# Split halves for the first weights' products with the convolved batch

## The chip, the cores and the metric

The kernel runs on one core of one Trainium2 chip. The metric is the device time of one execution in microseconds (us). Lower is better. A median of several runs is given, and beside it one execution that was profiled.

## The reference

Eight batches `x[b]` of 1024 rows by 128 columns pass through two graph networks that share one 1024 by 1024 adjacency matrix. What matters here is the first network:

```python
h = relu(layernorm(x))
h = relu(adj @ (h @ Wg0 + bg0))       # first graph convolution
h = relu(adj @ (h @ Wg1 + bg1))       # second graph convolution
for p in 1..4:                        # windows of p rows, LSTM of p steps,
    h[last row of each window] = lstm_p(windows of h)
x = x + h
```

The second network normalises `relu(layernorm(x))` with the adjacency's degrees, convolves it, multiplies by two more weights with a batch norm behind each, and adds the result to `x`.

## The kernel before

**Periods.** The batches go through a pipeline of periods. In period j four batches are in work at once: batch j is in front (its two graph convolutions), batch j-1 is in its LSTM, batch j-2 has ended its LSTM (its sum, its layer norm and the features of the second network are made), and batch j-3 is at the back (second network's convolution and hidden layer). The front batch is called "batch b" in this document. Periods 4 to 6 are a loop; the others are written out.

**Steps.** A period has 14 steps, one for each step of the LSTM. Steps 0 to 6 are those of windows of one and two rows, steps 7 to 9 the three steps of windows of three rows, steps 10 to 13 those of windows of four. In a step TensorE multiplies the state (`step`, L1169), from step 8 on also the recurrent state of the step before; ScalarE takes the four gates from the banks (`gates`, L574) and the tanh of the cell (L579); VectorE makes the cell (L835, L837, L840) and the new state (L851) and splits it into a rounded half and a rest (L731, L733), which the next step's products need. Other batches' work is put between the steps by hand: every engine has its own written order (`stage`), runs it strictly in that order, and waits on semaphores.

**Split halves.** A float32 product runs on TensorE in two instructions of its own. Most products of this kernel are instead made of rounded operands (type fp32r): each operand is held as a rounded half (hi) and a rest (lo), and `product` (L1162) issues three matmuls, hi by hi, hi by lo and lo by hi.

**The work around the change.** From the second batch on (b = 1 to 7) the first convolution comes ahead of the weights: `adj @ h` is made first, in two banks `acc[0]` and `acc[1]` of 512 columns (chunks 0 and 1), and then multiplied by Wg0 (`weighted` of TensorE, L1232 to L1239), as a plain float32 product. The order around it is:

- step 6 and 7, TensorE: the convolution into `acc[0]`, then the hi half of `acc[1]`.
- step 7, VectorE, behind its splitting of the state (`rec_lo`): for batch b-2 `features` and `features_lo` (L906 to L920) write `norm`, `f_hi` and `f_lo`.
- step 7, ScalarE, behind the gates of step 7: `convolved(front, 0)` (L597) copies `acc[0]` to `feat`.
- step 8, TensorE, behind the products of step 8: `weighted(front, 0)`, then the y_lo part of the convolution into `acc[1]` (8 matmuls of L1242), then step 9.
- step 8, ScalarE, behind the gates of step 8: `weighted_features(front, 0)` (L601), `convolved(front, 1)` (L597), then the gates of step 9.
- step 8, VectorE: the cell and state of step 8, then `weighted(front, 0)` (L898); for batch 1 alone `inverse_roots` (L805).
- step 9, TensorE: the second weights' products (L1228), hidden products of batch b-3 (batch 3 on; L1165 to L1167 with agg_hi), `weighted(front, 1)`, more hidden products; then step 10, which waits for the state that VectorE splits in step 9 (`state_lo`, L733).

Of the kernel before, what the change touches and what calls it, by code (L numbers as in the profile page):

```python
# [5 lines left out]
ALU = mybir.AluOpType  # L6
ACT = mybir.ActivationFunctionType
AX = mybir.AxisListType.X
F32 = mybir.dt.float32
F32R = mybir.dt.float32r  # L10

P = 128
B, T, D, H = 8, 1024, 128, 128
F = 256
NT = T // P
CH = 512
NC = T // CH
# [154 lines left out]
def wait_past(eng, sem, value):  # L172

    if isinstance(value, int) and value <= 0:
        return
    eng.wait_ge(sem, value)
# [7 lines left out]
def program(nc, x, adj_t, adj_rows, wg0, wg1, bg0, bg1, wih_t, whh_t, bih_t, bhh_t, w1_t, b1_t, g1_t, be1_t,  # L184
# [3 lines left out]
    with ExitStack() as ctx:  # L188
        def sem(name):
            return ctx.enter_context(nc.semaphore(name))  # L190
# [3 lines left out]
        at = [base]  # L194

        def place(name, shape, dt=F32):
            n = 4
            for s in shape[1:]:
                n *= s
            t = nc.alloc_sbuf_tensor_at(name, shape, dt, offset=at[0])  # L200
            at[0] += (n + 31) // 32 * 32
            return t
# [23 lines left out]
        cell = place("cell", [P, GW])  # L226
        cell_tanh = place("cell_tanh", [P, GW])
        xa = place("xa", [P, HELD, NT, D])
        norm = place("norm", [P, NT, D])
        hid_over_h2 = nc.alloc_sbuf_tensor_at("hidden_over_h2", [P, 4, CH], F32, offset=at[0])  # L230
        feat = place("feat", [P, T])
        h2 = place("h2", [P, TW])
        unsplit = place("unsplit", [P, T])
        hid_over_y = nc.alloc_sbuf_tensor_at("hidden_over_y", [P, 4, CH], F32, offset=at[0])
        y_hi = place("y_hi", [P, NT, H], F32R)
# [14 lines left out]
        dinv_row = place("dinv_row", [P, T])  # L250
        ident = place("ident", [P, P])
        ones = place("ones", [P, P])
        wg = place("wg", [P, 2, H])
        bg = place("bg", [P, 2, H])
        w1_hi = place("w1_hi", [P, F], F32R)
        w1_lo = place("w1_lo", [P, F], F32R)
# [63 lines left out]
        acc, small = [[pair[:, c * CH:(c + 1) * CH] for c in range(NC)] for pair in bank_pairs]  # L320
# [27 lines left out]
        def turn(g):  # L348
# [28 lines left out]
            [sem(f"{name}{which}") for which in range(2)]  # L377
            for name in ("ln_stats", "ln_moments", "ln_veps", "ln_rstd"))
        ln_done = sem("ln_done")
        w1_hi_set, w1_split = sem("w1_hi_set"), sem("w1_split")  # L380
        ln_scaled, norm_t, feat0 = sem("ln_scaled"), sem("norm_t"), sem("feat0")
        y_ps, y_summed, y_hi_set, y_lo_set = sem("y_ps"), sem("y_summed"), sem("y_hi_set"), sem("y_lo_set")
# [155 lines left out]
        def _(act):  # L538
# [42 lines left out]
            def half(buffer, c):  # L581
                return buffer[:, c * CH:(c + 1) * CH]
# [10 lines left out]
            def convolved(g, c):  # L593

                act.wait_ge(adj0_done, g.count(NC, c + 1))
                wait_past(act, y_ps, g.count(2 * NC, 0))
                act.activation(half(feat, c), acc[c][:, :], ACT.Identity).then_inc(feat0, 1)  # L597

            def weighted_features(g, c):
                act.wait_ge(y_summed, g.count(2 * NC, product_turn(g, 0, c)))  # L600
# [127 lines left out]
        def _(dve):  # L728
# [33 lines left out]
            def first_norm(g):  # L762
                dve.wait_ge(ln_rstd[0], g.count(1, 1))
                if g.loop is None and g.base == 1:
                    dve.wait_ge(norm_t, NC)
                for c in range(NC):
                    normalise(g, 0, slice(c * TPC, (c + 1) * TPC), rstd[:, 0, :]).then_inc(ln_done, 1)
# [114 lines left out]
            def norm_source(g, c):  # L882
# [7 lines left out]
                                         in1=y_hi[:, tiles, :].bitcast(F32), op0=ALU.max,  # L890
                                         op1=ALU.subtract).then_inc(y_lo_set, 1)

            def weighted(g, c):

                dve.wait_ge(y_ps, g.count(2 * NC, product_turn(g, 0, c)))
                if g.loop is None and g.base == 1:
                    dve.wait_ge(sums_ready, c + 1)
                dve.scalar_tensor_tensor(out=half(feat, c), in0=half(sums_row, c), scalar=first_bias[:, 0:1],  # L898
                                         in1=small[c][:, :], op0=ALU.mult, op1=ALU.add).then_inc(y_summed, 1)
# [16 lines left out]
            def features_lo(g, tiles, part):  # L916
                dve.wait_ge(f_hi_set, g.count(1, part))
                dve.scalar_tensor_tensor(out=f_lo[:, tiles, :], in0=norm[:, tiles, :], scalar=0.0,
                                         in1=f_hi[:, tiles, :].bitcast(F32), op0=ALU.max,
                                         op1=ALU.subtract).then_inc(f_lo_set, 1)  # L920
# [56 lines left out]
            def split_weight(n):  # L977
                hi, lo, staged, _source = weight_parts[n]
                dve.wait_ge(w_hi_ready, n + 1)
                dve.tensor_tensor(lo, staged, hi.bitcast(F32), ALU.subtract).then_inc(w_lo_ready, 1)  # L980
# [22 lines left out]
            def first_period(g):  # L1003
                ln_moments_of(g, 0, arriving=x_first_in)
                first_centred(g)
                first_source(g, 0)
                first_source(g, 1)
                split_adjacency(range(NT))
                dve.wait_ge(second_consts_in, 16 * (SECOND_CONSTS - FIRST_CONSTS))
                source(g, 1, 0)  # L1010
                source(g, 1, 1)
                dve.wait_ge(x_second_in, 16)
                ln_moments_of(Graph(1), 0)
                dve.wait_ge(consts_in, 16 * (CONSTS - SECOND_CONSTS))
                split(w1_stage, w1_hi[:, :], w1_lo[:, :], w1_hi_set, 1, w1_split)
                dve.tensor_tensor(bias[:, :], bias_in[:, 0, :], bias_in[:, 1, :], ALU.add).then_inc(consts_made, 1)
                for n in range(FIRST_WEIGHTS):
                    split_weight(n)
                first_norm(Graph(1))
                diagonal()  # L1020
                own_rests()
                first_split(g)
# [13 lines left out]
            def stage(coming, front, lstm, ended, back, late):  # L1036
# [6 lines left out]
                for k in range(NS):  # L1043
# [32 lines left out]
                        features(ended, slice(0, NT), 1)  # L1076
                    if k == (7 if front is not None else 9) and ended is not None and not alone:
                        features_lo(ended, slice(0, NT), 1)
                    if front is not None and k == 8:
                        weighted(front, 0)  # L1080
                        if second:
                            inverse_roots()
                    if front is not None and k == 9:
# [77 lines left out]
        def _(pe):  # L1161
            def product(bank, left, right, first=True, last=True):  # L1162

                (a_hi, a_lo), (b_hi, b_lo) = left, right
                pe.matmul(bank, a_hi, b_hi, start=first, stop=False)  # L1165
                pe.matmul(bank, a_hi, b_lo, start=False, stop=False)  # L1166
                return pe.matmul(bank, a_lo, b_hi, start=False, stop=last)  # L1167
# [64 lines left out]
            def weighted(g, c):  # L1232
                pe.wait_ge(feat0, g.count(NC, c + 1))
                wait_past(pe, y_summed, g.count(2 * NC, product_turn(g, 1, c) - 2 * NC))
                if g.loop is None and g.base == 1:
                    pe.wait_ge(sums_ready, c + 1)
                if c == 0:
                    wait_past(pe, hid_set, g.count(4, 4 - 4 * 4))
                pe.matmul(small[c][:, :], wg[:, 0, :], feat[:, c * CH:(c + 1) * CH], start=True, stop=True).then_inc(y_ps, 1)  # L1239

            def aggregate(bank, c, part, n, right, first=False, last=False):
                return pe.matmul(bank[:, :], part[:, n, :], right[:, n, c * CH:(c + 1) * CH], start=first, stop=last)  # L1242
# [342 lines left out]
```

## Time and profile before

| | us |
|---|---|
| median of 3 runs | 674.63 |
| lowest and highest run | 671.2, 674.83 |
| the profiled execution | 672.53 |
| its span, first to last instruction | 670.7 |
| TensorE busy | 636.1 (95%) |
| VectorE busy | 502.4 (75%) |
| ScalarE busy | 333.3 (50%) |

The profiled execution lies 2.1 us under the median, and 1.83 us of it are outside the span. Matmul records overlap each other, since a matmul starts before the one ahead has drained; what one costs in a full stream is the distance from start to start. In the rows, PE is TensorE, PEld its weight loads, DVE VectorE, ACT ScalarE.

### The profile page before, as it was taken

The page shows a single profiled execution, that of the slowest core. Times are in us where ns is not written, and L with a number is a line of the kernel's source. Part 1 is how long each engine was busy: PE and PEld are TensorE (multiplying, and loading weights), DVE is VectorE, ACT ScalarE, POOL GpSimd, SP SyncE. Part 2 cuts the span into 40 slices and gives each one's busy share as a digit, 9 for nine tenths or more (in the row PEclk, how much of TensorE's full clock was granted, in tenths as well). Part 3 has the DMA queues.
Part 4 walks back from the last instruction along what each step waited for, and adds up shares of the span by engine and source line. Part 5 has one row for each costly group of instructions (what it writes and reads, how often), then busy time and mean ns, then how long its engine had stood idle before and what let it go on. Part 6 is the DMA issues. An engine that isn't in the chain of part 4 may idle for free.

```text
span 670.7 us, 11439 instructions
## 1 busy us (share of the span) xinstructions
PE 636.1 (95%) x3746; PEld 552.6 (82%) x3746; DVE 502.4 (75%) x1351; ACT 333.3 (50%) x751; POOL 44.7 (7%) x61
## 2 busy tenths in 40 slices
PE   8989988989999999999999999999999989989995
PEld 7668787868998899889988899889988979878443
DVE  6887776777678777868787787777786577778675
ACT  5676445453453536354554454444535465432925
POOL 2501010011001000101010100110010001010000
PEclk9999999999999999999999999999999999999998
DMA  8940000010001100010000100010000000002606
GB/s 296 314 194 1 1 1 32 1 33 0 12 21 33 64 0 32 21 55 22 0 0 22 40 0 0 0 63 1 1 0 1 1 1 0 1 1 79 267 0 251
DMA packets 15339, 31.30 MB, mean 47 GB/s; under 512 B 2496, under 2 KB 3392, under 8 KB 15296
## 3 DMA queue, kind: packets, MB, share of 16 engines
q1 hardware_dynamic: 14864, 30.57, 12.5%
q8 instruction: 23, 0.38, 0.2%
q10 hardware_dynamic: 432, 0.20, 0.1%
q14 instruction: 20, 0.16, 0.1%
HBM read 20.80 MB, written 9.96 MB: 46 GB/s over the span
## 4 chain that ended last, share of the span: by engine, by line
PE 72%; DVE 13%; issue 7%; ACT 3%; POOL 0%; POOLq 0%; DVEq 0%; ACTq 0%
PE bank L1242 28%; PE bank L1165 11%; PE bank L1167 11%; PE bank L1166 11%; PE bank L1252 3%; PE bank L1251 3%; PE bank L1228 2%; DVE rec L851 2%; ACT cell_tanh L579 2%; PE bank L1239 1%; DVE state_lo L733 1%; DVE state_hi L731 1%; DVE norm L758 1%; ACT gate L574 1%; DVE cell L840 1%
## 5 line engine op out<-in xcount | busy, mean ns | idle before, releaser
L574 ACT ACTIVATE gate<-bank,bias 128x258 f32<-128x258 f32 (+1 forms) x392 | 170.3, 504 | 145.2 <-PE bank L1167 143.6
L1165 PE MATMUL bank<-state_hi,wih_hi 128*128 128x258 f32 (+1 forms) x392 | 120.4, 307 | 13.4 <-DVE state_lo L733 12.7
L1166 PE MATMUL bank<-state_lo,wih_hi 128*128 128x258 f32 (+1 forms) x392 | 117.7, 300 | 0.0
L1167 PE MATMUL bank<-state_hi,wih_lo 128*128 128x258 f32 (+1 forms) x392 | 117.6, 300 | 0.0
L1242 PE MATMUL bank<-adj_hi,y_hi 128*128 128x512 f32 x240 | 95.9, 399 | 2.5 <-DVE dinv_row L825 1.7
L1242 PE MATMUL bank<-adj_lo,y_hi 128*128 128x512 f32 x240 | 94.5, 394 | 0.0
L579 ACT ACTIVATE cell_tanh<-cell 128x258 f32<-128x258 f32 (+1 forms) x112 | 50.5, 451 | 87.1 <-DVE cell L840 57.8
L1165 PEld LDWEIGHTS bank<-state_hi,wih_hi 128*128 128x128 f32 x392 | 73.8, 188 | 22.0 <-DVE state_lo L733 14.8
L851 DVE TENSOR_TENSOR rec<-gate,cell_tanh 128x258 f32<-128x258 f32 (+1 forms) x104 | 48.9, 470 | 55.2 <-ACT cell_tanh L579 55.2
L1166 PEld LDWEIGHTS bank<-state_lo,wih_hi 128*128 128x128 f32 x392 | 74.0, 189 | 3.0 <-issue 0.2
L1167 PEld LDWEIGHTS bank<-state_hi,wih_lo 128*128 128x128 f32 x392 | 74.0, 189 | 0.0
L1165 PE MATMUL bank<-rec_hi,whh_hi 128*128 128x258 f32 (+1 forms) x224 | 65.9, 294 | 1.9 <-DVE rec_lo L733 1.9
L1167 PE MATMUL bank<-rec_hi,whh_lo 128*128 128x258 f32 (+1 forms) x224 | 65.7, 293 | 0.0
L1166 PE MATMUL bank<-rec_lo,whh_hi 128*128 128x258 f32 (+1 forms) x224 | 65.4, 292 | 0.0
L1242 PE MATMUL bank<-adj_hi,y_lo 128*128 128x512 f32 x240 | 64.6, 406 | 0.0
L1242 PEld LDWEIGHTS bank<-adj_hi,y_lo 128*128 128x128 f32 x240 | 44.7, 188 | 12.8 <-issue 3.3
L1242 PEld LDWEIGHTS bank<-adj_hi,y_hi 128*128 128x128 f32 x240 | 45.2, 188 | 12.0 <-DVE dinv_row L825 1.9
L835 DVE TENSOR_TENSOR gate<-gate 128x258 f32<-128x258 f32 (+1 forms) x56 | 25.0, 447 | 37.8 <-ACT gate L574 37.8
L1242 PEld LDWEIGHTS bank<-adj_lo,y_hi 128*128 128x128 f32 x240 | 45.3, 189 | 8.4
L1165 PEld LDWEIGHTS bank<-rec_hi,whh_hi 128*128 128x128 f32 x224 | 42.4, 189 | 3.0 <-DVE rec_lo L733 3.0
L832 DVE TENSOR_TENSOR cell<-gate 128x344 f32<-128x344 f32 (+1 forms) x56 | 26.5, 473 | 22.4 <-ACT gate L574 22.4
L1166 PEld LDWEIGHTS bank<-rec_lo,whh_hi 128*128 128x128 f32 x224 | 42.5, 190 | 0.0
(203 smaller groups left out, 1167.2 us busy)
## 6 DMA issues: line engine op xcount, KB each, us to landing
hidden_scratch<-hb SPq DMA_DIRECT2D x16, 256.0 KB, 2.0
hidden<-hidden_scratch SPq DMA_DIRECT2D x4, 1024.0 KB, 9.0
xa<-x_dram SPq DMA_DIRECT2D x7, 512.0 KB, 4.0
xa<-adj_t_dram SPq DMA_DIRECT2D x4, 512.0 KB, 8.6
rows_over_f<-adj_rows_dram SPq DMA_DIRECT2D x4, 512.0 KB, 5.2
out_dram<-xa SPq DMA_DIRECT2D x4, 512.0 KB, 3.8
adj_over_own<-adj_t_dram SPq DMA_DIRECT2D x3, 512.0 KB, 10.0
x_scratch<-xa SPq DMA_DIRECT2D x3, 512.0 KB, 2.6
```

What stands on the lines that cost most here:

```text
L574: act.activation(gate[:, q, st.own], gate_ps[q][:, 0:n], ACT.Tanh if q == CELL else ACT.Sigmoid, bias=bias[:, (st.p - 1) * GATES + q:(st.p ...
L579: act.activation(cell_tanh[:, st.own], cell[:, st.own], ACT.Tanh).then_inc(tanh_ready, 1)
L832: dve.tensor_tensor(cell[:, own], gate[:, IN, own], gate[:, CELL, own], ALU.mult).then_inc(cell_ready, 1)
L835: dve.tensor_tensor(gate[:, CELL, own], gate[:, IN, own], gate[:, CELL, own], ALU.mult).then_inc(cand_ready, 1)
L851: dve.tensor_tensor(rec[:, own], gate[:, OUT, own], cell_tanh[:, own], ALU.mult).then_inc(h_ready, 1)
L1165: pe.matmul(bank, a_hi, b_hi, start=first, stop=False)
L1166: pe.matmul(bank, a_hi, b_lo, start=False, stop=False)
L1167: return pe.matmul(bank, a_lo, b_hi, start=False, stop=last)
L1228: last = pe.matmul(small[c][:, i * P:(i + 1) * P], feat[:, n * P:(n + 1) * P], wg[:, which, :], start=True, stop=True)
L1242: return pe.matmul(bank[:, :], part[:, n, :], right[:, n, c * CH:(c + 1) * CH], start=first, stop=last)
L1251: pe.matmul(bank[:, a:a + PAIR], part[:, n, :], own[:, n, :], start=first, stop=False)
L1252: return pe.matmul(bank[:, z:z + PAIR], part[:, n, :], right[:, n, c * CH + z:c * CH + z + PAIR], start=False, stop=last)
```

## The change

The plain float32 product of Wg0 with the convolved batch becomes a product of split halves. Wg0 is split once, in the first period, by VectorE: its rounded half goes into the room of the first row of biases, its rest into the room of Wg0 itself. The convolved chunk is rounded by ScalarE straight from the bank into `conv_hi`, which lies in the room of `norm`; VectorE subtracts that from the bank into `conv_lo`, which lies in the room of `unsplit`. TensorE then issues three matmuls for a chunk in place of one float32 product (which the trace shows as two matmuls).

Since `conv_hi` lies over `norm`, ScalarE waits ahead of writing it for the two last readers of `norm`: the batch's own `norm_source` (step 1), and `features_lo` of batch b-2 (count b-1 of `f_lo_set`). VectorE's `convolved_lo` of chunk 0 stands in step 7 behind `features_lo`, that of chunk 1 in step 8 behind `weighted` and ahead of `inverse_roots`; each waits for ScalarE. The semaphore `feat0`, for which TensorE's `weighted` waits, is now raised by VectorE.

```diff
+        conv_hi = nc.alloc_sbuf_tensor_at("conv_hi", [P, T], F32R, offset=at[0])
         norm = place("norm", [P, NT, D])
...
+        conv_lo = nc.alloc_sbuf_tensor_at("conv_lo", [P, T], F32R, offset=at[0])
         unsplit = place("unsplit", [P, T])
...
+        w0_lo = nc.alloc_sbuf_tensor_at("w0_lo", [P, H], F32R, offset=at[0])
         wg = place("wg", [P, 2, H])
+        w0_hi = nc.alloc_sbuf_tensor_at("w0_hi", [P, H], F32R, offset=at[0])
         bg = place("bg", [P, 2, H])
...
             def convolved(g, c):
                 act.wait_ge(adj0_done, g.count(NC, c + 1))
                 wait_past(act, y_ps, g.count(2 * NC, 0))
-                act.activation(half(feat, c), acc[c][:, :], ACT.Identity).then_inc(feat0, 1)
+
+                act.wait_ge(y_lo_set, g.count(2 * NC, NC))
+                wait_past(act, f_lo_set, g.count(1, -1))
+                act.activation(half(conv_hi, c), acc[c][:, :], ACT.Identity).then_inc(conv_hi_set, 1)
...
+            def convolved_lo(g, c):
+
+                dve.wait_ge(conv_hi_set, (g.count(NC, c + 1 - NC)))
+                dve.tensor_tensor(half(conv_lo, c), acc[c][:, :], half(conv_hi, c).bitcast(F32), ALU.subtract).then_inc(feat0, 1)
...
                 for n in range(FIRST_WEIGHTS):
                     split_weight(n)
+                split(wg[:, 0, :], w0_hi[:, :], w0_lo[:, :], w0_hi_set, 1, w0_split)
                 first_norm(Graph(1))
...
+                    if front is not None and k == 7:
+                        convolved_lo(front, 0)
                     if front is not None and k == 8:
                         weighted(front, 0)
+                        convolved_lo(front, 1)
                         if second:
                             inverse_roots()
...
-                pe.matmul(small[c][:, :], wg[:, 0, :], feat[:, c * CH:(c + 1) * CH], start=True, stop=True).then_inc(y_ps, 1)
+                if g.loop is None and g.base == 1:
+                    pe.wait_ge(w0_split, 1)
+                at = slice(c * CH, (c + 1) * CH)
+                product(small[c][:, :], (w0_hi[:, :], w0_lo[:, :]), (conv_hi[:, at], conv_lo[:, at])).then_inc(y_ps, 1)
```

## Rows read from the trace of the kernel before

**Rows 1.** Busy time by stretch: length, busy of each engine (count), granted TensorE clock, DMA.

```profile
200.00:280.00 80.00, 80.00 (x478) 71.84 (x477) 62.06 (x186) 37.66 (x90) 5.75 (x6) 1.00 0.08 27
```

**Rows 2.** Chain that ended last, from 285 us: start, length, engine and line.

```profile
285.28 0.86 PE bank L1239 x2
286.14 1.86 PE bank L1242 x8
```

**Rows 3.** Timeline of ScalarE, steps 7 to 9 of batch 4: start, length, instruction, idle before.

```profile
276.79 1.53 ACT L574 ACTIVATE gate<-bank,bias 128x344 f32<-128x344 f32 x3 [2.29 <-PE bank L1167]
...
278.95 0.58 ACT L597 ACTIVATE feat<-bank 128x512 f32<-128x512 f32 x1
283.90 1.96 ACT L574 ACTIVATE gate<-bank,bias 128x344 f32<-128x344 f32 x4 [4.37 <-PE bank L1167]
...
289.80 0.58 ACT L597 ACTIVATE feat<-bank 128x512 f32<-128x512 f32 x1
290.44 1.96 ACT L574 ACTIVATE gate<-bank,bias 128x344 f32<-128x344 f32 x4
```

**Rows 4.** Timeline of VectorE, steps 7 to 9 of batch 4.

```profile
283.54 1.23 DVE L918 SCALAR_TENSOR_TENSOR f_lo<-norm,f_hi 128x1024 fp32r<-128x1024 f32 x1
284.96 0.52 DVE L835 TENSOR_TENSOR gate<-gate 128x344 f32<-128x344 f32 x1 [0.19 <-ACT gate L574]
...
288.48 0.74 DVE L898 SCALAR_TENSOR_TENSOR feat<-weights_in,bn,bank 128x512 f32<-128x512 f32 x1
291.49 0.52 DVE L835 TENSOR_TENSOR gate<-gate 128x344 f32<-128x344 f32 x1 [2.26 <-ACT gate L574]
...
294.58 0.52 DVE L733 TENSOR_TENSOR state_lo<-rec,state_hi 128x344 fp32r<-128x344 f32 x1
```

**Rows 5.** Timeline of TensorE, steps 8 to 10 of batch 4.

```profile
285.12 1.02 PE L1239 MATMUL bank<-feat,wg 128*128 128x512 f32 x2
...
295.48 0.28 PE L1165 MATMUL bank<-state_hi,wih_hi 128*128 128x258 f32 x1
```

**Rows 6.** Instructions of line L951 (VectorE, bank and buffer to buffer): shortest, median, longest ns.

```profile
L951 DVE TENSOR_TENSOR unsplit<-bank,dinv_row x16: 682/684/693, 192.0 to 615.1; 128x512 f32<-128x512 f32 x16
```

**Rows 7.** Timeline of VectorE, cell of step 8 of batch 3, behind `features_lo`.

```profile
213.01 0.52 DVE L835 TENSOR_TENSOR gate<-gate 128x344 f32<-128x344 f32 x1 [0.33 <-ACT gate L574]
```

**Rows 8.** Timeline of VectorE around step 8 of batch 2.

```profile
140.91 1.23 DVE L918 SCALAR_TENSOR_TENSOR f_lo<-norm,f_hi 128x1024 fp32r<-128x1024 f32 x1
142.05 0.51 DVE L835 TENSOR_TENSOR gate<-gate 128x344 f32<-128x344 f32 x1
```

**Rows 9.** Timeline of TensorE, steps 8 to 10 of batch 2.

```profile
139.94 1.02 PE L1239 MATMUL bank<-feat,wg 128*128 128x512 f32 x2
...
151.96 0.39 PE L1165 MATMUL bank<-state_hi,wih_hi 128*128 128x258 f32 x1 [2.39 <-DVE state_lo L733]
```

**Rows 10.** Timeline of ScalarE in step 8 of batch 1.

```profile
77.36 0.58 ACT L597 ACTIVATE feat<-bank 128x512 f32<-128x512 f32 x1
```

**Rows 11.** Timeline of VectorE, steps 8 and 9 of batch 1.

```profile
71.92 0.52 DVE L835 TENSOR_TENSOR gate<-gate 128x344 f32<-128x344 f32 x1 [0.80 <-ACT gate L574]
...
76.70 1.22 DVE L805 TENSOR_TENSOR spread<-ident,dinv 128x1024 f32<-128x1024 f32 x1
78.84 0.52 DVE L835 TENSOR_TENSOR gate<-gate 128x344 f32<-128x344 f32 x1 [0.92 <-ACT gate L574]
```

**Rows 12.** Timeline of TensorE at step 10 of batch 1.

```profile
82.47 0.39 PE L1165 MATMUL bank<-state_hi,wih_hi 128*128 128x258 f32 x1 [0.24 <-DVE state_lo L733]
```

**Rows 13.** Timeline of VectorE in the first period.

```profile
32.37 0.42 DVE L733 TENSOR_TENSOR w_lo<-hb,w_hi 128x256 fp32r<-128x256 f32 x1
...
39.46 0.34 DVE L731 CAST state_hi<-h 128x344 fp32r<-128x344 f32 x1 [0.38 <-ACT h L621]
```

**Rows 14.** Busy time by stretch: batch 2's wait at step 10, and the end.

```profile
149.50:152.00 2.50, 0.11 (x2) 0.05 (x1) 1.88 (x5) 0.49 (x1) 0.00 (x0) 1.00 0.00 0
...
667.00:671.00 4.00, 0.00 (x0) 0.00 (x0) 0.00 (x0) 0.00 (x0) 0.00 (x0) 0.50 0.40 150
```

More of the change, by code:

```diff
@@ L379, in program @@
         ln_done = sem("ln_done")
+        w0_hi_set, w0_split, conv_hi_set = sem("w0_hi_set"), sem("w0_split"), sem("conv_hi_set")
         w1_hi_set, w1_split = sem("w1_hi_set"), sem("w1_split")
```

## The prediction

> **What bounds the kernel now.** I read the busy times by stretch first. From 200 to 280 us TensorE is busy for 80.00 of 80.00 us [rows 1]: in periods 3 to 7 it sets the time, and whatever lengthens or holds its stream there is paid in full. The chain of waits comes next, for the length of one piece in the full stream: the float32 product of a chunk takes 0.86 us, and eight matmuls of 512 columns on rounded operands take 1.86 us, 0.23 us each [rows 2]. Last come the timelines of the three engines around step 8, for what stands close behind TensorE. In batch 4 VectorE ends `features_lo` at 283.54 + 1.23 = 284.77 us, and TensorE starts the product in question at 285.12 us [rows 4, 5]. ScalarE had the copy of the bank done at 279.53 us, over 5 us ahead of that; it takes the gates of step 8 at 283.90 us, as soon as TensorE gives them [rows 3]. VectorE waits for these gates and starts the cell at 284.96 us [rows 4]. Two steps later `state_lo` ends at 294.58 + 0.52 = 295.10 us, and TensorE starts the products that need it at 295.48 us, without a wait [rows 4, 5]. So the recurrent chain runs only 0.4 us ahead of TensorE at step 10. The reader should see two things: the product itself is on the path, and so, after 0.4 us, is everything that makes the gates of step 8 later.
>
> **What the change gives.** Three matmuls of 0.23 us, 0.70 us, stand in place of 0.86 us [rows 2]: 0.16 us less a chunk, 0.32 us a batch, 2.3 us over 14 chunks if nothing waits. The matmul of rounded operands with the same shape stands in the stream right behind, so this price is known.
>
> **What it puts in front, batch 4.** ScalarE's rounding may no longer start when the bank is ready; it waits for `features_lo`, which ends at 284.77 us. VectorE's own order fixes that end. The gates of step 8 stand behind the rounding in ScalarE's order, so they queue behind the wait. Step by step:
>
> - Rounding: from 284.8 to 285.4 us, at the copy's 0.58 us [rows 3]; the output type alone differs.
> - The rest: VectorE makes it from 285.4 to 286.1 us. The nearest row has the same shape, a bank and a buffer in and a buffer out, 0.68 us [rows 6]. VectorE can do nothing else in the meantime: the cell of step 8 stands behind it.
> - TensorE: the product starts at 286.15 us in place of 285.12 us, 1.03 us late. Behind it on TensorE stand the eight y_lo matmuls and step 9; they wait too. With 0.32 us given back by both chunks it would be at step 10 0.7 us late.
> - Gates of step 8: ScalarE starts them at some 285.35 us in place of 283.90 us. The cell follows the gates by 1.05 us (from 290.44 to 291.49 us a step later [rows 3, 4]), so it starts at 286.4 us in place of 284.96 us, 1.4 us late; by then VectorE is through with the rest.
> - Step 8 on: `weighted` of VectorE (288.48 us [rows 4]) is 1.4 us late, and so is the second rounding, 291.2 us in place of 289.80 us [rows 3]. The gates of step 9 follow half a us behind it, at 291.7 us in place of 290.44 us: 1.25 us late. That they waited for TensorE before takes 0.15 us out of the lateness.
> - The second rest (0.68 us) lies in the 2.26 us in which VectorE waits for these gates [rows 4]: rounding to 291.8 us, the rest to 292.5 us, the cell at 292.7 us. Nothing, as long as the gates are that late; without this cover it would cost up to 0.68 us.
> - Step 10: `state_lo` ends 1.25 us late, at 296.35 us, and TensorE starts at 296.4 to 296.5 us in place of 295.48 us. The chain, at 1.0 us, is later than TensorE's own 0.7 us, and sets it.
>
> So batch 4 loses 1.0 us, and 5 and 6 the same, since the loop runs the same order. From step 10 on TensorE and the chain are shifted alike, and nothing in a full stream gives it back.
>
> **The other batches.** In batch 3 VectorE sits idle for 0.33 us between `features_lo` and the cell of step 8, where in batch 4 it is 0.19 us [rows 4, 7]: `features_lo` is earlier by 0.14 us against the chain, so the lateness is 0.9 us; batch 7 is taken like batch 3, as both are written out of the loop. In batch 2 VectorE is the path: `features_lo` ends at 142.14 us, and the cell starts without a wait at 142.05 us (the tail of one overlaps the next) [rows 8]. Now rounding (to 142.75 us), then the gates of step 8 behind it, then 1.05 us to the cell, 143.75 us: 1.7 us late. TensorE meanwhile stands from 139.94 us to some 143.5 us, 3.6 us, but it had waited 2.39 us for `state_lo` at step 10 [rows 9], so it comes there 0.9 us late by itself (3.6 less 0.3 less 2.39), and the chain's 1.7 us decides. In batch 1 no features stand ahead, and the first rest fits into 0.80 us of VectorE's idle time ahead of the cell of step 8 [rows 11]. The second rest must wait for ScalarE's rounding, which ends at 77.94 us [rows 10], and the 1.22 us of `inverse_roots`, begun at 76.70 us before, now stand behind it [rows 11]: rest to 78.65 us, roots to 79.8 us, cell at 79.75 us in place of 78.84 us. TensorE waits there at step 10 already [rows 12], so 0.9 us is paid.
>
> Splitting Wg0 adds two VectorE instructions of 128 columns in the first period. Each takes at most the 0.42 us of 256 columns, and 0.38 us of idle time lies behind them [rows 13]: between nothing and 0.5 us; I take 0.1 us, as half the columns should take nearer 0.25 us each.
>
> **Sum.** 0.1 + 0.9 (batch 1) + 1.7 (batch 2) + 2 x 0.9 (3 and 7) + 3 x 1.0 (4 to 6) = 7.5 us. On the profiled execution's 672.53 us that is 680.0 us; that execution lies 2.1 us under the median of 674.63 us, from which it would be 682.1 us. I forecast 681 us. Lower bound: TensorE's own lateness alone in batches 3 to 7 (0.6 to 0.7 us), 1.4 us in batch 2 and 0.6 us in batch 1, nothing for the split: 5.3 us. Upper bound: 1.4 us in each of batches 3 to 7, 2.0 and 1.2 us in 2 and 1, 0.5 us for the split, 10.7 us.
>
> **Rivals.**
> - *Paid once.* A held TensorE is later against VectorE, so in the next batch `features_lo` might come earlier against the product and no longer hold it. Then 0.1 + 0.9 + 1.7 + 1.0 - 4 x 0.32 = 2.4 us: 674.9 us. For it: VectorE is busy for only 62.06 of 80 us [rows 1]. Against: `features` stands behind step 7's state, whose gates waited 2.29 us for TensorE [rows 3], so VectorE is tied to TensorE again just before. Chance 0.07.
> - *Faster: the wait is met in time.* If `features_lo` ended 1.3 us earlier (before 283.5 us in batch 4), rounding and rest would be made before 285.12 us and the gates would not be held: the 2.3 us come in, 670.2 us (672.3 us from the median). Against: the rows have it at 284.77 us, and nothing in the change moves it. Chance 0.03.
> - *The clock falls.* TensorE stands 3.6 us in batch 2. Through the 2.39 us of before, the granted clock stayed at 1.00; at the end, with no matmuls, it is 0.50 (1.2 GHz) [rows 14]. If it fell, the work from the product to step 10, some 9.6 us long before (139.94 us to 2.39 us ahead of 151.96 us [rows 9]), would take up to twice that, and with 1.7 us absorbed as above at most 9 us more, 689 us. Chance 0.04. The Trainium skill, "TensorE: Matmul & The Clock Gate", section "Why this matters for your kernels", warns of this: long pauses between bursts of matmuls bring the array back to its half rate. By that rule batch 2 is the place to look, while the pauses of 1 us in the other batches are shorter than one that left the clock alone here.
>
> **Chances.** Forecast 0.86; paid once 0.07; faster 0.03; clock 0.04. A measurement of this kernel can tell about 0.5%, 3.4 us, from no change. The forecast is slower by over that, with its lower bound (5.3 us) too; paid once lies within. Faster 0.02, same 0.09, slower 0.89. The range goes from 5.3 us on the profiled execution, less the 1.3 us by which the fastest run lies under it, to 10.7 us on the median: 676.5 to 685.3 us.
>
> **What would show it.** TensorE idle ahead of the new product of chunk 0, released by `conv_lo`: some 1 us in batches 3 to 7, 3.6 us in batch 2, none in batch 1. ScalarE's `conv_hi` of chunk 0 released by `f_lo`. The gates of step 8 starting right behind it. A wait of 0.2 to 0.4 us at step 10 for `state_lo`. Three matmuls 0.23 us apart. Wrong would be: no wait ahead of `conv_hi`, or a clock under 1.00 behind batch 2's pause.

## The result and the profile after

The changed kernel takes 684.21 us (median of 4 runs, 681.87 to 684.77) against 674.67 us before (median of 4): the ratio is 1.0139, with an interval of 1.0116 to 1.0162. It is slower by 9.5 us. The profiled execution took 684.77 us, with a span of 683.0 us (before 670.7) and a mean granted clock of TensorE of 0.988 (before 0.997). In the profile after, the product is L1183 to L1185, the gates are L580, the rounding L606, the rest L905, the cell L844, the convolution L1263.

The busy rows of the page first.

```profile
PE 640.4 (94%) x3760; PEld 559.2 (82%) x3760; DVE 511.9 (75%) x1367; ACT 332.2 (49%) x751; POOL 44.7 (7%) x61
```

TensorE is busy for 4.3 us more, although float32 products went out: longer busy time with less work hints at a slower clock. Next come the waits by pair of instructions (us in total, times, longest), the rows that are new.

```profile
PE bank L1183 <- DVE conv_lo L905: 8.4, 6, 3.5
ACT conv_hi L606 <- DVE f_lo L932: 34.7, 6, 5.8
DVE conv_lo L905 <- ACT conv_hi L606: 12.7, 13, 1.4
```

A new chain stands in six of the seven batches: `features_lo` releases ScalarE's rounding, that releases VectorE's rest, and that releases TensorE. The 34.7 us of ScalarE cost nothing in themselves; what counts is what stands behind. Batch 4 shows it: the timeline of ScalarE answers to [rows 3].

```profile
284.00 1.52 ACT L580 ACTIVATE gate<-bank,bias 128x344 f32<-128x344 f32 x3 [2.30 <-PE bank L1185]
...
292.00 0.60 ACT L606 ACTIVATE conv_hi<-bank 128x512 fp32r<-128x512 f32 x1 [5.75 <-DVE f_lo L932]
292.50 1.86 ACT L580 ACTIVATE gate<-bank,bias 128x344 f32<-128x344 f32 x4
...
298.32 0.58 ACT L606 ACTIVATE conv_hi<-bank 128x512 fp32r<-128x512 f32 x1
298.81 1.96 ACT L580 ACTIVATE gate<-bank,bias 128x344 f32<-128x344 f32 x4
```

The gates of step 7 start 7.21 us later than before; that is what the earlier batches lost. The gates of step 8 start 8.60 us later: this batch's wait adds 1.4 us, and they stand right behind the rounding. VectorE in the same steps answers to [rows 4].

```profile
290.75 1.22 DVE L932 SCALAR_TENSOR_TENSOR f_lo<-norm,f_hi 128x1024 fp32r<-128x1024 f32 x1
292.63 0.69 DVE L905 TENSOR_TENSOR conv_lo<-bank,conv_hi 128x512 fp32r<-128x512 f32 x1 [0.66 <-ACT conv_hi L606]
293.51 0.52 DVE L844 TENSOR_TENSOR gate<-gate 128x344 f32<-128x344 f32 x1 [0.18 <-ACT gate L580]
...
298.93 0.69 DVE L905 TENSOR_TENSOR conv_lo<-bank,conv_hi 128x512 fp32r<-128x512 f32 x1 [1.18 <-ACT conv_hi L606]
299.86 0.52 DVE L844 TENSOR_TENSOR gate<-gate 128x344 f32<-128x344 f32 x1 [0.24 <-ACT gate L580]
...
302.96 0.52 DVE L742 TENSOR_TENSOR state_lo<-rec,state_hi 128x344 fp32r<-128x344 f32 x1
```

The second rest lies in a wait that VectorE had anyway: it idles 1.18 us ahead of it and 0.24 us behind. TensorE answers to [rows 5].

```profile
293.55 0.50 PE L1183 MATMUL bank<-conv_hi,w_hi 128*128 128x512 f32 x1 [1.05 <-DVE conv_lo L905]
293.88 0.39 PE L1184 MATMUL bank<-conv_lo,w_hi 128*128 128x512 f32 x1
294.11 0.40 PE L1185 MATMUL bank<-conv_hi,w_lo 128*128 128x512 f32 x1
294.35 2.02 PE L1263 MATMUL bank<-adj_hi,y_lo 128*128 128x512 f32 x8
...
301.60 0.39 PE L1183 MATMUL bank<-conv_hi,w_hi 128*128 128x512 f32 x1
...
302.29 0.39 PE L1183 MATMUL bank<-agg_hi,w_hi 128*128 128x512 f32 x1
...
303.68 0.30 PE L1183 MATMUL bank<-state_hi,wih_hi 128*128 128x258 f32 x1
```

The second product takes 0.69 us from start to start, as priced. The first takes 0.80 us, because the first matmul behind a pause needs 0.33 us to the next one. Step 10 starts 8.20 us later than before, so the batch lost 0.99 us; and it starts without a wait.

Batch 2 is where the clock comes in. TensorE answers to [rows 9].

```profile
145.90 0.80 PE L1183 MATMUL bank<-conv_hi,w_hi 128*128 128x512 f32 x1 [3.53 <-DVE conv_lo L905]
146.49 0.63 PE L1184 MATMUL bank<-conv_lo,w_hi 128*128 128x512 f32 x1
146.92 0.63 PE L1185 MATMUL bank<-conv_hi,w_lo 128*128 128x512 f32 x1
147.35 3.62 PE L1263 MATMUL bank<-adj_hi,y_lo 128*128 128x512 f32 x8
...
158.33 0.39 PE L1183 MATMUL bank<-state_hi,wih_hi 128*128 128x258 f32 x1 [1.75 <-DVE state_lo L742]
```

The eight y_lo matmuls need 3.62 us in place of 1.86 us [rows 2]. The busy times by stretch (length, busy of PE, PEld, DVE, ACT, POOL with counts, granted clock, DMA) say why, and show the two other places.

```profile
86.50:89.50 3.00, 3.00 (x8) 2.31 (x8) 1.87 (x5) 2.33 (x9) 0.00 (x0) 0.50 0.00 0
...
142.00:144.00 2.00, 0.37 (x3) 0.08 (x1) 1.93 (x4) 0.00 (x0) 0.00 (x0) 1.00 0.23 34
144.00:147.00 3.00, 1.10 (x3) 0.91 (x4) 2.06 (x4) 2.35 (x5) 0.00 (x0) 0.58 0.40 152
147.00:151.00 4.00, 4.00 (x11) 3.14 (x10) 2.55 (x5) 1.12 (x3) 0.00 (x0) 0.50 0.02 4
...
200.00:280.00 80.00, 79.16 (x494) 72.26 (x493) 62.57 (x174) 38.45 (x94) 4.04 (x4) 1.00 0.08 27
...
666.00:670.00 4.00, 3.46 (x17) 3.40 (x18) 1.86 (x2) 2.86 (x3) 0.00 (x0) 0.59 0.35 131
```

The granted clock fell to 0.50 (1.2 GHz) while TensorE stood, and TensorE worked at it until 151 us. It fell in batch 1 (from 86.50 us) and near the end too.

The table sorts the loss by batch. For each profiled execution it has how much later than before the first product of batch 1 starts (column "first", before 72.08 us), then how much more each later `features_lo` is late; these start at 140.91, 211.46, 283.54, 355.49, 427.44, 499.35 and 577.07 us before. A * marks a stretch with granted clock under 0.99 in it while TensorE worked. In experiment 5 the product stands elsewhere in the order, so b1 there holds the first stretch as well.

| us | first | b1 | b2 | b3 | b4 | b5 | b6 | b7 |
|---|---|---|---|---|---|---|---|---|
| forecast | 0.1 | 0.9 | 1.7 | 0.9 | 1.0 | 1.0 | 1.0 | 0.9 |
| changed kernel | -0.13 | 2.41* | 4.10* | 0.83 | 0.99 | 1.01 | 1.02 | 0.82 |
| 1 other room | 0.22 | 0.88 | 0.80 | -0.04 | 0.28 | 0.30 | 0.23 | -0.05 |
| 2 the waits alone | 0.10 | 0.02 | 2.57* | 0.83 | 0.96 | 0.95 | 0.89 | 1.02* |
| 3 pause filled | 0.39 | 0.92 | 3.12* | 0.88 | 0.95 | 0.93 | 0.89 | 0.82 |
| 4 roots ahead | 0.04 | 0.00 | 4.22* | 0.84 | 1.02 | 1.01 | 0.98 | 0.85 |
| 5 other places | | -0.14 | 1.94* | 0.03 | 0.23 | 0.20 | 0.20 | 0.02 |
| 6 early halves | 0.09 | 0.10 | 1.12* | -0.33 | -0.28 | -0.32 | -0.34 | -0.22* |
| 7 early, pause filled | 0.22* | 1.58* | 0.03 | -0.33 | -0.29 | -0.34 | -0.33 | -0.31 |
| 8 before, pause filled | 0.04 | 0.02 | 0.01 | 0.00 | 0.01 | 0.02 | -0.05 | 0.23* |

Batches 3 to 7 of the changed kernel, at full clock, lose what was forecast to a tenth. Batches 1 and 2 lose 3.9 us more than forecast. From the last `features_lo` to the end it is 1.2 us more, but that stretch moves from -1.4 to 0.9 us in the other executions, so not all of it can be put down to the clock.

### The profile page after: what moved, and what is told of

Same layout as the page of the kernel before. It is cut to its first block, busy times and chain, and to the rows that moved or that the text cites. A ratio compares the mean times of both kernels' runs of the same rounds, so it can differ in the third digit from the quotient of the medians.

```text
span 683.0 us, 11503 instructions
## 1 busy us (share of the span) xinstructions
PE 640.4 (94%) x3760; PEld 559.2 (82%) x3760; DVE 511.9 (75%) x1367; ACT 332.2 (49%) x751; POOL 44.7 (7%) x61
## 4 chain that ended last, share of the span: by engine, by line
PE 57%; DVE 24%; issue 9%; ACT 5%; POOL 0%; DVEq 0%; POOLq 0%; ACTq 0%
PE bank L1263 21%; PE bank L1183 10%; PE bank L1185 9%; PE bank L1184 9%; DVE rec L860 3%; DVE norm L767 3%; ACT cell_tanh L585 3%; PE bank L1273 2%; PE bank L1272 2%; PE bank L1246 2%; DVE state_hi L740 1%; DVE cell L849 1%; DVE f_lo L932 1%; DVE gate L844 1%; DVE state_lo L742 1%
## 5 line engine op out<-in xcount | busy, mean ns | idle before, releaser
L580 ACT ACTIVATE gate<-bank,bias 128x258 f32<-128x258 f32 (+1 forms) x392 | 169.5, 504 | 123.8 <-PE bank L1185 122.5
L1183 PE MATMUL bank<-state_hi,wih_hi 128*128 128x258 f32 (+1 forms) x392 | 120.7, 308 | 14.0 <-DVE state_lo L742 13.3
L1185 PE MATMUL bank<-state_hi,wih_lo 128*128 128x258 f32 (+1 forms) x392 | 117.5, 300 | 0.0
L1263 PE MATMUL bank<-adj_hi,y_hi 128*128 128x512 f32 x240 | 96.8, 403 | 2.5 <-DVE dinv_row L834 1.7
L1263 PE MATMUL bank<-adj_lo,y_hi 128*128 128x512 f32 x240 | 95.3, 397 | 0.0
L1183 PEld LDWEIGHTS bank<-state_hi,wih_hi 128*128 128x128 f32 x392 | 73.9, 188 | 23.0 <-DVE state_lo L742 15.4
L1185 PEld LDWEIGHTS bank<-state_hi,wih_lo 128*128 128x128 f32 x392 | 74.1, 189 | 0.0
L1183 PE MATMUL bank<-rec_hi,whh_hi 128*128 128x258 f32 (+1 forms) x224 | 65.8, 294 | 1.0 <-DVE rec_lo L742 1.0
L1185 PE MATMUL bank<-rec_hi,whh_lo 128*128 128x258 f32 (+1 forms) x224 | 65.6, 293 | 0.0
L1263 PE MATMUL bank<-adj_hi,y_lo 128*128 128x512 f32 x240 | 63.4, 402 | 0.0
L1263 PEld LDWEIGHTS bank<-adj_hi,y_hi 128*128 128x128 f32 x240 | 45.5, 190 | 12.3 <-DVE dinv_row L834 1.9
L1263 PEld LDWEIGHTS bank<-adj_hi,y_lo 128*128 128x128 f32 x240 | 45.8, 193 | 10.4
L1263 PEld LDWEIGHTS bank<-adj_lo,y_hi 128*128 128x128 f32 x240 | 45.8, 191 | 8.5
L844 DVE TENSOR_TENSOR gate<-gate 128x258 f32<-128x258 f32 (+1 forms) x56 | 25.0, 446 | 25.4 <-ACT gate L580 25.4
L1183 PEld LDWEIGHTS bank<-rec_hi,whh_hi 128*128 128x128 f32 x224 | 42.3, 189 | 1.8 <-DVE rec_lo L742 1.8
```

The costliest lines, as they stand in the source:

```text
L580: act.activation(gate[:, q, st.own], gate_ps[q][:, 0:n], ACT.Tanh if q == CELL else ACT.Sigmoid, bias=bias[:, (st.p - 1) * GATES + q:(st.p ...
L844: dve.tensor_tensor(gate[:, CELL, own], gate[:, IN, own], gate[:, CELL, own], ALU.mult).then_inc(cand_ready, 1)
```

## The experiments

All eight compute the whole result. Beside the first four the kernel before took 674.75 us (17 runs), beside the last four 674.42 us (26 runs); a ratio and a difference from the kernel before go by these. The line numbers shift by a few from kernel to kernel, so the tile names say what a row is.

**1. Another room for the rounded half.** `conv_hi` lies over `feat`, which nobody needs then, in place of `norm`; so ScalarE's two new waits go out.

```diff
-        conv_hi = nc.alloc_sbuf_tensor_at("conv_hi", [P, T], F32R, offset=at[0])
         norm = place("norm", [P, NT, D])
...
+        conv_hi = nc.alloc_sbuf_tensor_at("conv_hi", [P, T], F32R, offset=at[0])
         feat = place("feat", [P, T])
...
-                act.wait_ge(y_lo_set, g.count(2 * NC, NC))
-                wait_past(act, f_lo_set, g.count(1, -1))
```

> The changed kernel, but the rounded half lies in the room of feat in place of norm, so ScalarE waits for no features and rounds chunk 0 when the bank is ready. Theory (the wait for features_lo on ScalarE, with the gates of step 8 queued behind it, is what costs): batches 3 to 7 lose 0 to 0.1 us each, since the rest, made at once behind features_lo, holds the cell of step 8 by 0.45 us, most of which the chain has spare or the shorter products give back; batch 2 loses 0.7 us, batch 1 still 0.9 us. In all 1.7 to 2.1 us over the kernel before, plus 0 to 4 us if the clock still falls in batches 1 and 2: 676 to 680 us. Rival (the rest on VectorE is what costs): within 1 us of the changed kernel's 684.2 us.

Measured: 677.26 us, ratio 1.0041 (1.0025 to 1.0058). Of the loss of a batch of the loop, 1.0 us, 0.7 us goes away, and of batch 2's 1.70 us (worked out below) 0.9 us. So the waits for `features_lo` are the larger part of the cause. The work on VectorE is the smaller one, and it was expected too low: batches 4 to 6 lose 0.23 to 0.30 us, where 0 to 0.1 us was expected. What is left in batch 4 shows on TensorE: VectorE's place for the first rest still makes it late.

```profile
287.45 0.49 PE L1181 MATMUL bank<-conv_hi,w_hi 128*128 128x512 f32 x1 [0.31 <-DVE conv_lo L903]
287.78 0.40 PE L1182 MATMUL bank<-conv_lo,w_hi 128*128 128x512 f32 x1
```

In batch 2 of this execution TensorE still stands for 2.70 us, and this time the clock does not fall. The row of TensorE is followed by the clock in the stretch behind the pause:

```profile
143.89 0.50 PE L1181 MATMUL bank<-conv_hi,w_hi 128*128 128x512 f32 x1 [2.70 <-DVE conv_lo L903]
...
144.00:152.00 8.00, 8.00 (x46) 7.14 (x46) 5.43 (x11) 3.72 (x8) 0.00 (x0) 1.00 0.01 4
```

**2. The waits alone.** The kernel before, with its float32 product, takes only the two waits ahead of ScalarE's copy of the bank.

```diff
             def convolved(g, c):
...
+                act.wait_ge(y_lo_set, g.count(2 * NC, NC))
+                wait_past(act, f_lo_set, g.count(1, -1))
                 act.activation(half(feat, c), acc[c][:, :], ACT.Identity).then_inc(feat0, 1)
```

> The kernel before, with only the two new waits put ahead of ScalarE's copy of the convolved chunk; float32 product, no rounding, no rest. Theory (ScalarE's wait and the gates queued behind it set the loss, not the rest): batches 2 to 7 lose what they lose in the changed kernel, 1.7 + 0.9 + 3 x 1.0 + 0.9 = 6.5 us, batch 1 nothing; plus 0 to 2.4 us by the clock in batch 2, as TensorE's pause there is 2.9 us: 681 to 683.5 us. Rival (TensorE's own pause ahead of the product is what costs): 0.3 to 0.4 us in each of batches 3 to 7, 677 us at most.

Measured: 680.04 us, ratio 1.0085 (1.0067 to 1.0103): somewhat under the range expected, far over the rival's 677 us. Batches 3 to 6 lose 0.83 to 0.96 us each, as in the changed kernel, though no split and no product of halves is there. In batch 4 TensorE shows which way the loss takes.

```profile
289.14 1.12 PE L1241 MATMUL bank<-feat,wg 128*128 128x512 f32 x2 [0.34 <-ACT feat L599]
...
299.37 0.40 PE L1169 MATMUL bank<-agg_hi,w_lo 128*128 128x512 f32 x1
299.84 0.38 PE L1167 MATMUL bank<-state_hi,wih_hi 128*128 128x258 f32 x1
```

The product starts 4.02 us later than before, where the batch came in 3.52 us late: 0.50 us by TensorE's own wait. Step 10 starts 4.36 us late, and from the matmul ahead of it to its own start it is 0.47 us in place of 0.24 us: the held gates, through the state, set it. So ScalarE's wait alone costs nearly all of what a full batch loses.

**3. The pause of batch 2 filled.** The changed kernel issues 15 float32 matmuls of ones into a bank that is overwritten later, ahead of the wait for batch 2's first halves. (In every batch that wait now stands behind two others of `weighted`.)

```diff
             def weighted(g, c):
-                pe.wait_ge(feat0, g.count(NC, c + 1))
...
+                if c == 0 and g.loop is None and g.base == 2:
+                    for _n in range(15):
+                        pe.matmul(small[0][:, 0:P], ones[:, :], ones[:, :], start=True, stop=True)
+                pe.wait_ge(feat0, g.count(NC, c + 1))
```

> The changed kernel with 15 small float32 matmuls of ones put into batch 2's pause ahead of the product of chunk 0, into the bank that the product then overwrites. Theory (the pause of 3.5 us lets the clock fall to 1.2 GHz, and the slow products behind it cost 2.4 us): no half clock in batch 2, step 10 there 1.7 us later than before in place of 4.1 us, 681.8 us where the clock of batch 1 falls as in the profile. Rival (the clock falls anyway, or its fall is off the path): 684 us.

Measured: 679.86 us, ratio 1.0073 (1.0053 to 1.0093), 4.4 us under the changed kernel. TensorE in batch 2:

```profile
141.24 3.51 PE L1258 MATMUL bank<-ones 128*128 128x128 f32 x30
144.94 0.50 PE L1183 MATMUL bank<-conv_hi,w_hi 128*128 128x512 f32 x1 [0.18 <-DVE conv_lo L905]
...
154.99 0.39 PE L1183 MATMUL bank<-state_hi,wih_hi 128*128 128x258 f32 x1 [1.84 <-DVE state_lo L742]
```

and the clock in two stretches of it:

```profile
138.00:146.00 8.00, 7.07 (x51) 6.41 (x50) 6.90 (x17) 2.35 (x5) 0.97 (x1) 1.00 0.22 68
155.00:158.00 3.00, 3.00 (x14) 2.62 (x15) 2.31 (x4) 0.58 (x2) 0.00 (x0) 0.67 0.00 0
```

With the pause filled the clock stays at 1.00 through the place where it fell before. Step 10 of batch 2 starts 3.03 us later than before (154.99 against 151.96 us), and 1.31 us of that were brought in from batch 1. So batch 2 loses 1.72 us up to there at full clock, as predicted, where the changed kernel loses 4.09 us. In this execution the clock fell behind the next wait instead, the 1.84 us of step 10, which is why batch 2 still lost 3.12 us in all. The clock is the extra loss, then, and filling one pause leaves the next one open. The median is under the 681.8 us expected, which counted on a fall of the clock in batch 1; it did not fall there in the profiled execution.

**4. The inverse roots ahead of the second rest.** In batch 1 of the changed kernel VectorE makes `inverse_roots` first.

```diff
                         weighted(front, 0)
-                        convolved_lo(front, 1)
                         if second:
                             inverse_roots()
+                        convolved_lo(front, 1)
```

> The changed kernel with the rest of chunk 1 behind inverse_roots in batch 1 in place of ahead of it. Theory (the roots held behind the rest are what batch 1 loses): the cell of step 9 of batch 1 starts where it did before, 0.9 us earlier than in the changed kernel, and where the pauses of TensorE around step 10 are short again the clock does not fall there, 1.5 us more: 681.8 to 683.3 us. Rival (batch 1's loss is elsewhere): 684.2 us.

Measured: 682.81 us, ratio 1.0117 (1.01 to 1.0134), and batch 1 loses nothing. VectorE and then TensorE there:

```profile
76.75 1.22 DVE L814 TENSOR_TENSOR spread<-ident,dinv 128x1024 f32<-128x1024 f32 x1
78.01 0.69 DVE L905 TENSOR_TENSOR conv_lo<-bank,conv_hi 128x512 fp32r<-128x512 f32 x1
78.89 0.52 DVE L844 TENSOR_TENSOR gate<-gate 128x344 f32<-128x344 f32 x1 [0.18 <-ACT gate L580]
```

```profile
82.51 0.39 PE L1183 MATMUL bank<-state_hi,wih_hi 128*128 128x258 f32 x1 [0.56 <-DVE state_lo L742]
```

In the changed kernel the rest came first, at 77.85 us, the cell started at 79.59 us, and TensorE waited 1.41 us at step 10. The order alone costs the 0.86 us that batch 1 lost up to step 10.

**5. Other places for the first rest and its product.** Room and roots as in 1 and 4; the first rest stands behind the cell of step 8, the product behind the y_lo matmuls.

```diff
-                    if front is not None and k == 7:
-                        convolved_lo(front, 0)
...
+                    if k == 8 and front is not None:
+                        convolved_lo(front, 0)
                     if k == NS - 1 and front is not None:
...
+                        convolution_lo(front, 0, 1)
                         weighted(front, 0)
-                        convolution_lo(front, 0, 1)
```

> The rounded half in the room of feat, no wait for features; VectorE makes the rest of chunk 0 in step 8 between the cell and the state (where it waits 0.56 us for the tanh), the rest of chunk 1 behind inverse_roots; TensorE makes the product of chunk 0 behind the eight y_lo matmuls instead of ahead of them. Theory (what costs is work put between features_lo and the cell of step 8): batches 3 to 7 change by -0.1 to 0.1 us each, batch 1 by 0.1 us, batch 2 by 0.3 to 0.5 us, since there TensorE stands 2.5 us for the later rest: 674.5 to 676 us, the upper end where the clock falls in batch 2. Rival (the split product costs wherever its halves are made): 677 us as with the room alone.

Measured: 676.86 us, ratio 1.0032 (1.0016 to 1.0047). A miss: batches 4 to 6 still lose 0.20 to 0.23 us each. TensorE and then ScalarE in batch 4:

```profile
289.22 0.50 PE L1181 MATMUL bank<-conv_hi,w_hi 128*128 128x512 f32 x1 [0.26 <-DVE conv_lo L903]
```

```profile
292.63 1.96 ACT L580 ACTIVATE gate<-bank,bias 128x344 f32<-128x344 f32 x4 [0.42 <-PE bank L1183]
```

The cell's chain ahead of the rest made it too late even for the later place of the product. The time is the one that the rival gave, 677 us; experiment 6 shows that its reason, a cost wherever the halves are made, does not hold.

**6. Both halves a step earlier.** Room and roots as before; ScalarE rounds the first chunk in step 6, VectorE makes its rest in step 7 ahead of `features`. TensorE's order is that of the changed kernel.

```diff
-                        if k == 7:
+                        if k == 6:
                             convolved(front, 0)
...
-                    if front is not None and k == 7:
-                        convolved_lo(front, 0)
...
+                    if k == 7 and front is not None:
+                        convolved_lo(front, 0)
                     if k == NS - 1 and front is not None:
```

> As the kernel before it in this list, but ScalarE rounds chunk 0 in step 6, where it waits over 2 us for the gates of step 7, VectorE makes its rest in step 7 between the cell and the state, and TensorE's order is that of the changed kernel. Theory: both halves are there ahead of features, nothing holds the gates or the cell of step 8, and the 0.32 us a batch that three matmuls save come in where TensorE sets the time: -0.3 us in each of batches 3 to 7, +0.1 us in batches 1 and 2, 1.3 us in all: 673.3 to 673.6 us against 674.75 us. Rival (the chain at step 10, which had 0.4 us to spare, holds TensorE, so that the gain is lost again): 674.5 to 675 us.

Measured: 672.75 us, ratio 0.9977 (0.9966 to 0.9987): 1.7 us under the kernel before, where the changed kernel was 9.5 us over it. The gain expected was 1.2 to 1.5 us. TensorE in batch 4:

```profile
286.10 0.39 PE L1181 MATMUL bank<-conv_hi,w_hi 128*128 128x512 f32 x1
286.34 0.40 PE L1182 MATMUL bank<-conv_lo,w_hi 128*128 128x512 f32 x1
286.57 0.40 PE L1183 MATMUL bank<-conv_hi,w_lo 128*128 128x512 f32 x1
```

There is no wait ahead, and batches 3 to 6 each gain the 0.32 us that two chunks were priced at (0.28 to 0.34 us). So the chain at step 10 does not take the gain back, and the rival is out. Batch 2 still lost 1.12 us, at a low clock from step 10's wait of 2.56 us on.

**7. The same with the pause of batch 2 filled.** Ten matmuls of ones stand in step 9 of batch 2, ahead of the wait for step 10's state.

```diff
+                        if front.loop is None and front.base == 2:
+                            for _n in range(10):
+                                pe.matmul(acc[0][:, 0:P], ones[:, :], ones[:, :], start=True, stop=True)
```

> The kernel just listed, with ten small float32 matmuls of ones put into TensorE's pause of 2.4 us at step 10 of batch 2. Theory (pauses in batches 1 and 2 let the clock fall in part of the runs): fewer runs with a mean clock under 0.995, median 0.5 to 2 us lower than without them. Rival (the falls of the clock come from other pauses): the same median within 0.5 us.

Measured: 670.6 us, ratio 0.9941 (0.9923 to 0.9959), the fastest of all: 3.8 us under the kernel before and 2.15 us under experiment 6, a little more than the 2 us expected at most. The mean clock was under 0.995 in 2 of 6 runs, and in 10 of 12 in experiment 6. Batch 2 at the end of step 9, TensorE and then the clock:

```profile
151.04 2.39 PE L1496 MATMUL bank<-ones 128*128 128x128 f32 x20
153.77 0.39 PE L1181 MATMUL bank<-state_hi,wih_hi 128*128 128x258 f32 x1 [0.33 <-DVE state_lo L740]
```

```profile
149.00:153.00 4.00, 4.00 (x34) 3.87 (x33) 2.87 (x6) 2.47 (x6) 0.00 (x0) 1.00 0.02 4
...
82.00:87.00 5.00, 2.74 (x14) 2.17 (x14) 4.61 (x9) 1.88 (x5) 0.00 (x0) 0.91 0.00 0
```

Batch 2 loses 0.03 us. In this execution the clock fell in batch 1 instead, although the roots stand ahead there and the wait at step 10 is 0.56 us.

**8. The kernel before with the same ten matmuls**, at the same place.

```diff
+                        if front.loop is None and front.base == 2:
+                            for _n in range(10):
+                                pe.matmul(acc[0][:, 0:P], ones[:, :], ones[:, :], start=True, stop=True)
```

> The kernel before the change, with the same ten small matmuls in the pause of batch 2. Theory: as above, 0.5 to 2 us lower than 674.75 us. Rival: 674.75 us within 0.5 us.

Measured: 672.75 us, ratio 0.9974 (0.9962 to 0.9985), so 1.7 us come from the filled pause alone, in a kernel whose first profile showed the clock at 1.00 there. The mean clock was under 0.995 in 3 of 10 runs, and in 25 of the 26 runs of the kernel before beside them. Experiment 7, whose interval lies wholly below this one, is 2.15 us faster: that is what the split is worth with its halves made early. The prediction's price of 2.3 us, 0.32 us in each of seven batches, is borne out in five: in the table batches 3 to 7 of experiment 7 gain 1.60 us. Batches 1 and 2, where TensorE waits for the state at step 10 in any case, gain nothing (0.10 us lost in batch 1 of experiment 6, 0.03 us in batch 2 of experiment 7). The other half microsecond between the medians is not traced to a place.

## Why the prediction was right, and where it was not

**The mechanism, step by step.** Counted from the 7.21 us by which batch 4 came in late, the prediction's times answer to the rows after: rounding at 292.0 us (292.00), gates of step 8 at 292.6 us (292.50), the cell at 293.6 us (293.51), the second rounding at 298.4 us (298.32), the second rest done at 299.7 us (299.62) under its cover, `state_lo` done at 303.6 us (303.48). Batch 2's cell of step 8 was put 1.7 us late; it started at 146.03 us, which is 3.98 us behind [rows 8], 1.70 us of it beyond the 2.28 us brought in from batch 1. TensorE stood there for 3.53 us, predicted 3.6 us. Experiment 3, at full clock up to step 10, measured the 1.7 us there directly. The prediction also had TensorE itself 0.9 us late there; it overlooked that TensorE had waited at step 9 of batch 2 as well:

```profile
145.66 0.42 PE L1165 MATMUL bank<-rec_hi,whh_hi 128*128 128x344 f32 x1 [0.90 <-DVE rec_lo L733]
```

In experiment 3 TensorE still waits 1.84 us at step 10, where 1.7 us less 0.9 us would leave 0.8 us. The chain sets the start in either case, so the sum is not touched. Batch 1 lost 0.86 us up to step 10 in the changed kernel and in experiments 1 and 3 alike, predicted 0.9 us. Batches 1 to 7 without the clock come to 0.86 + 1.70 + 0.83 + 0.99 + 1.01 + 1.02 + 0.82 = 7.2 us, predicted 7.4 us. Experiments 1, 2 and 6 bear out that the wait for `features_lo` causes it. The rival "paid once" is out: each batch pays anew. So is "faster", since its condition was not met: `features_lo` came no earlier. Where the halves are made in time (experiment 6), batches 3 to 6 do gain the full 0.32 us.

**Step 10: right in size, for another reason.** The prediction had the chain at 1.0 us set step 10, with a wait of 0.2 to 0.4 us for `state_lo`, and TensorE itself 0.7 us late. No wait is shown at 303.68 us: TensorE's own lateness is 0.99 us and sets it. Missed were two small terms. TensorE starts the product 0.23 us behind the end of the rest (293.32 to 293.55 us), where the prediction had 0.05 us; and the first chunk gives back 0.06 us in place of 0.16 us, since its first matmul is slow behind the pause. The chain is hardly earlier: experiment 2, with the chain's wait and little of TensorE's, lost 0.96 us in this batch. In the changed kernel `state_lo` is done 0.20 us ahead of step 10, and experiment 2 needed 0.13 us from the one to the other (299.71 to 299.84 us). So the two limits lie within 0.1 us, and by this estimate taking away TensorE's alone would have brought next to nothing.

**The split of Wg0** was put at 0.1 us. The first product started from 0.13 us earlier to 0.39 us later than before in the kernels that hold it, and 0.04 and 0.10 us later in two that don't. That is too scattered to tell.

**The clock: the step that failed.** The prediction gave "the clock falls" a chance of 0.04, because in one execution the clock had stayed at 1.00 through a pause of 2.39 us. It fell in the pause of 3.53 us in batch 2, which the prediction had named as a sign of being wrong, and in this execution in batch 1 too, which the prediction had not looked at. That cost 2.40 us in batch 2 (4.10 less 1.70) and 1.5 us in batch 1 (2.41 less 0.86; the eight matmuls of L1263 behind the spread roots took 3.64 us, and 2.13 us before). The price of up to 9 us named there was too high, for the clock came back within some 7 us, at 151 us. The rule of the Trainium skill, "TensorE: Matmul & The Clock Gate", section "Why this matters for your kernels", that long pauses between bursts of matmuls bring the array back to half rate, is borne out by the rows of batch 2.

The reason that the prediction gave does not hold: the length of one pause in one execution does not tell whether the clock falls. It stayed at 1.00 through 2.70 us in batch 2 of experiment 1. It fell at pauses of 1.84, 2.31, 2.56 and 2.81 us in batch 2 of experiments 3, 5, 6 and 2, and behind waits of 1.41 and 1.70 us in batch 1 of the changed kernel. In batch 7 of experiments 2, 6 and 8 it fell at about 548 to 556 us, around two waits of 0.78 and 1.06 us, and cost some 0.1 to 0.2 us. So the prediction's ground for calling pauses of 1 us safe does not hold: single ones left the clock at 1.00 in batches 3 to 7 of the changed kernel, but two waits close together need not.

How often it falls is not a matter of the changed kernel alone. The mean granted clock of the 43 runs of the kernel before beside the experiments lies from 0.991 to 0.997, their times from 676.49 to 672.31 us, and its profiled execution was at the fast end; the four runs of the changed kernel lie from 0.988 to 0.994. At 0.994 the one took 674.2 us (median of 16 runs, 672.77 to 674.48) and the other 681.87 us (one run), 7.7 us more, which is about the predicted sum. At 0.991 it is 676.0 us (median of 8 runs) and 683.69 us (one run), 7.7 us again. The median's 9.5 us are thus some 7.2 us of waits, and the rest, some 2 us, more time at the lower clock. This share is worked out, with one run of the changed kernel at each clock, and not measured by itself; experiment 3 (4.4 us less with one pause filled) and experiment 8 support it.

**The number.** The forecast of 681.0 us lay 3.2 us under the measured 684.21 us, within the range. Against the forecast from the median (682.1 us) it is 2.1 us, about the clock's share. That the range held is in part luck: its upper end, 685.3 us, was made of longer waits, which did not come, and the clock, which was not in it, took their room.

## What to carry to other kernels

A room shared with another stage's buffer brings that stage's order with it: ask not only when the wait ends, but what stands behind the waiting instruction on its engine (here the gates of a recurrence) and place both producers a step earlier before judging the arithmetic. A new pause of TensorE in a part that isn't full can be charged twice, once as the wait and again as matmuls at half clock behind it: 1.70 and 2.40 us in batch 2 here. One profiled execution that kept its clock through a pause says little. The spread of the runs' mean clocks tells whether it is typical, and a kernel with small matmuls in the pause shows what it costs (1.7 us in experiment 8).

## What the runs showed of the hardware

- In batch 4 of the changed kernel the first matmul of 512 columns behind the pause takes 0.33 us to the next start, those behind it 0.23 us (0.31 to 0.34 us at full clock in the other batches and experiments). The last record ahead of the pause ends some 0.16 us behind the point where the next matmul would have started. So a pause costs a full stream some 0.26 us beyond the idle time that the profile shows.
- Where the clock falls varies between executions of like kernels. Behind the unfilled pause of 3.53 us in batch 2 it fell in both profiled executions that have it; in batch 1 it fell in the changed kernel and in experiment 7, but not in experiments 1 and 3, which have the same waits there as the changed kernel (1.41 to 1.43 us, then 1.68 to 1.70 us). In batch 2 it stayed at 1.00 behind 2.70 us in experiment 1 and fell behind 1.84 us in experiment 3.
- It stayed at 1.00 through each pause that was filled with small matmuls, in three profiled executions (experiments 3, 7 and 8), though it fell at another place in all three. Experiment 8 gained 1.7 us by the filling without any other change.
